# Routed experts on sorted blocks of chosen token rows instead of on every token

### What does this kernel compute?

```python
gate_probs = jax.nn.softmax(x @ gate_w.T, axis=-1)          # 16 experts
top_v, top_i = jax.lax.top_k(gate_probs, 4)
top_v = jax.nn.softmax(top_v, axis=-1)
combine = jnp.einsum('tk,tke->te', top_v, jax.nn.one_hot(top_i, 16))
routed = jnp.zeros_like(x)
for e in range(16):                                          # 128 -> 512 -> 128, exact gelu
    routed = routed + combine[:, e:e+1] * _mlp(x, re_w1[e], re_b1[e], re_w2[e], re_b2[e])
shared = (_mlp(x, se_w1[0], ...) + _mlp(x, se_w1[1], ...)) / 2
h = h + routed + shared
```

### What does the change do?

In the mix phase the kernel also stores the normalised rows in token order (`scr["xn"]`) and ranks every (token, chosen expert) pair within its group: products with a triangular matrix of ones count the earlier rows of the same expert, counts are rounded up to 128, and a scan gives each expert its first row. At most 16 + 15 = 31 blocks of 128 rows result; a table `owner` names each block's expert. In the tower GpSimd scatters each token's row to its four places in memory (16 indirect DMAs a group). Blocks are loaded back two at a time with their owner's first-layer weights and bias, transposed, put through the expert with products of 128 columns, and stored; 16 indirect gathers bring each token's four result rows back, and VectorE adds them with their weights. Only the second-layer weights of the routed experts stay resident. The routed blocks come first, in 16 steps, and the two shared experts after them, still on 512 columns. The result is summed in place, the two memory areas are cleared in the tokens phase, and some buffers share space.

```diff
+            sp.wait_ge(blank_done, ONE + 1)
+            for to in ("xs", "ys"):
+                for i in range(2 * ROWS // (16 * P)):
+                    sp.dma_start(scr[to][i * 16 * P:(i + 1) * 16 * P, :].rearrange("(p r) n -> p (r n)", p=P),
+                                 blank[:, :]).then_inc(blank_stored, 16)
...
+            of_tile = above[:, :, :].rearrange("p (g q) e -> p g q e", q=QT)
+            for q in range(QT):
+                dst = ps_l[q // 2][:, (q % 2) * G * E:(q % 2 + 1) * G * E]
+                nc.tensor.matmul(dst, before_me[:, :], of_tile[:, :, q, :], start=True, stop=(q == 0))
+                for r in range(q):
+                    nc.tensor.matmul(dst, all_ones[:, :], of_tile[:, :, r, :], start=False, stop=(r == q - 1))
+            for q in range(QT):
+                last = nc.tensor.matmul(ps_n[:, 0:G * E], all_ones[:, :], of_tile[:, :, q, :],
+                                        start=(q == 0), stop=(q == QT - 1))
+            last.then_inc(ranked, 1)
...
+            key, k8 = keep["key"], keep["k8"]
+            done(nc.vector.tensor_scalar(held[:, :], ps_n[:, 0:G * E], float(P - 1), None, ALU.add))
+            done(nc.vector.tensor_scalar(held2[:, :], held[:, :], -P, None, ALU.bitwise_and))
+            done(nc.vector.tensor_copy(padded[:, :], held2[:, :]))
+            done(nc.vector.tensor_tensor_scan(upto_e[:, :], flat(restart)[:, 0:G * E], padded[:, :], 0.0, ALU.mult, ALU.add))
+            done(nc.vector.tensor_tensor(first[:, :], upto_e[:, :], padded[:, :], ALU.subtract))
+            done(nc.vector.tensor_tensor(first[:, :], first[:, :], flat(ring), ALU.add))
+            by_tile = key[:, :, :].rearrange("p (g q) e -> p g q e", q=QT)
+            of_group = lambda x: x.rearrange("p (g e) -> p g e", e=E)
+            for q in range(QT):
+                last = nc.vector.tensor_tensor(by_tile[:, :, q, :], of_group(ps_l[q // 2][:, (q % 2) * G * E:(q % 2 + 1) * G * E]),
+                                               of_group(first[:, :]), ALU.add)
+            done(last)
+            done(nc.vector.scalar_tensor_tensor(out=flat(key), in0=flat(key), scalar=1.0, in1=flat(above),
+                                                op0=ALU.add, op1=ALU.mult))
+            for t in range(SEQ):
+                last = nc.vector.max(k8[:, t, :], key[:, t, :])
+            done(last)
+            done(nc.vector.tensor_scalar(keep["idx"][:, :, :], k8[:, :, 0:TOP], -1.0, None, ALU.add))
+            done(nc.vector.tensor_scalar(passed[:, :, :].rearrange("p g e -> p (g e)"), upto_e[:, :], edge[:, 0:1], None, ALU.is_le))
+            done(nc.vector.tensor_reduce(n_passed[:, :], passed[:, :, :], X, ALU.add))
+            nc.vector.tensor_scalar(owner[:, :], n_passed[:, :], float(E - 1), 2.0, ALU.min, ALU.add).then_inc(owner_done, 1)
...
-    S = E + SH
     FC = F // P
+    TOP = 4
+    NB = QT * TOP + E - 1
+    BS = (NB + 1) // 2
+    S = BS + SH
+    HD = NB + SH * FC
+    RING = 4
+    LEAD = 3
...
+            def block_step(k, s):
+                if s >= RING:
+                    wait_apart(sp, cst, sm["hid_done"], k * HD + 2 * (s - RING) + 2)
+                elif after_first(k):
+                    wait_apart(sp, cst, sm["hid_done"], (k - 1) * HD + min(2 * (s - RING + BS) + 2, NB))
+                wait_rows(sp, cst, sm["sent"], k + 1)
+                n = len(blocks(s))
+                sp.dma_start(xr[:, s % RING, 0:n, :], scr["xs"][ds(slot(k) + 2 * s * P, n * P), :]
+                             .rearrange("(b p) n -> p b n", p=P)).then_inc(block_in[s % RING], 16)
+                for b in blocks(s):
+                    e = sp.value_load(owner[0:1, ds((2 * s + b) * G + k, 1)], min_val=SH, max_val=S - 1)
+                    sp.dma_start(w1r[:, s % RING, b, :], d["w1b"][:, ds(e, 1), :].rearrange("p a n -> p (a n)")
+                                 ).then_inc(block_in[s % RING], 16)
+            def block_store(k, s):
+                wait_apart(sp, cst, sm["y_out"], k * BS + s + 1)
+                n = len(blocks(s))
+                sp.dma_start(scr["ys"][ds(slot(k) + 2 * s * P, n * P), :].rearrange("(b p) n -> p b n", p=P),
+                             ys[:, s % RING, 0:n, :]).then_inc(y_stored[s % RING], 16)
...
+            def send(j):
+                wait_apart(pool, cst, sm["xd_in"], j * 16 + 16)
+                if not isinstance(j, int) or j:
+                    wait_rows(pool, cst, sm["sent"], j)
+                nc.gpsimd.tensor_copy(idx_out[:, :].rearrange("p (t k) -> p t k", k=TOP),
+                                      idx[:, ds(j * QT, QT), :]).then_inc(sm["idx_sent"], 1)
+                wait_apart(pool, cst, sm["idx_sent"], j + 1)
+                wait_apart(pool, cst, sm["t_turned"], max(j - 1, 0) * BS if isinstance(j, int) else (j - 1) * BS)
+                for t in range(QT):
+                    for c in range(TOP):
+                        nc.gpsimd.indirect_dma_start(
+                            out=scr["xs"], out_offset=bass.IndirectOffsetOnAxis(ap=idx_out[:, t * TOP + c:t * TOP + c + 1], axis=0),
+                            in_=xd[:, t, :], in_offset=None).then_inc(sm["sent"], 16)
+            def fetch(j):
+                wait_apart(pool, cst, sm["merged"], j * TOP)
+                nc.gpsimd.tensor_copy(idx_back[:, :].rearrange("p (t k) -> p t k", k=TOP),
+                                      idx[:, ds(j * QT, QT), :]).then_inc(sm["idx_got"], 1)
+                wait_apart(pool, cst, sm["idx_got"], j + 1)
+                for i in range(RING):
+                    wait_apart(pool, cst, y_stored[i], j * (16 * (BS // RING)) + 16 * (BS // RING))
+                pool.wait_ge(sm["wk_done"], ONE + TOP)
+                for t in range(QT):
+                    for c in range(TOP):
+                        nc.gpsimd.indirect_dma_start(
+                            out=yg[:, t, c, :], out_offset=None, in_=scr["ys"],
+                            in_offset=bass.IndirectOffsetOnAxis(ap=idx_back[:, t * TOP + c:t * TOP + c + 1], axis=0),
+                        ).then_inc(sm["got"], 16)
...
+            def turn_rows(k, s):
+                pe.wait_ge(block_in[s % RING], landed(k, s))
+                pe.wait_ge(sm["x_turned"], ONE + k * BS + s)
+                if s in (1, 2) and after_first(k):
+                    pe.wait_ge(sm["y_added"], ONE + k * SH - 2 + s)
+                if s >= 3:
+                    pe.wait_ge(sm["y_out"], ONE + k * BS + s - 2)
+                elif s == 0 and after_first(k):
+                    pe.wait_ge(sm["y_out"], ONE + k * BS - 1)
+                bank = ps_y[(s - 1) % 2 if s else 0]
+                for b in blocks(s):
+                    last = tr(bank[:, 2 * P + b * P:3 * P + b * P], xr[:, s % RING, b, :], ident[:, :])
+                last.then_inc(sm["t_turned"], 1)
             def hidden(k, s):
-                if s == 0:
+                if s < BS:
+                    pe.wait_ge(sm["x_turned"], ONE + k * BS + s + 1)
+                    for b in blocks(s):
+                        n = 2 * s + b
+                        pe.wait_ge(sm["hid_done"], ONE + k * HD + max(n - 1, 0))
+                        for c in range(FC):
+                            last = mm(ps_h[n % 2][:, col(c)], w1r[:, s % RING, b, col(c)], xs[:, s % 2, col(b)],
+                                      start=True, stop=True)
+                        last.then_inc(sm["h_ready"], 1)
+                    return
+                j = s - BS
+                if j == 0:
                     pe.wait_ge(sm["xm_in"], ONE + k * 16 + 16)
                 for c in range(FC):
-                    n = s * FC + c
-                    pe.wait_ge(sm["hid_done"], ONE + k * (S * FC) + max(n - 1, 0))
-                    mm(ps_h[n % 2][:, :], w1[:, s, col(c)], xm[:, :], start=True, stop=True).then_inc(sm["h_ready"], 1)
+                    n = NB + j * FC + c
+                    pe.wait_ge(sm["hid_done"], ONE + k * HD + max(n - 1, 0))
+                    mm(ps_h[n % 2][:, :], w1[:, j, col(c)], xm[:, :], start=True, stop=True).then_inc(sm["h_ready"], 1)
             def expert_out(k, s, half):
+                if s < BS:
+                    if half not in blocks(s):
+                        return
+                    if half == 0:
+                        if s >= 2:
+                            pe.wait_ge(sm["y_out"], ONE + k * BS + s - 1)
+                        elif after_first(k):
+                            pe.wait_ge(sm["y_added"], ONE + k * SH - 1 + s)
+                    pe.wait_ge(sm["hid_done"], ONE + k * HD + 2 * s + half + 1)
+                    e = pe.value_load(owner[0:1, ds((2 * s + half) * G + k, 1)], min_val=SH, max_val=S - 1)
+                    for c in range(FC):
+                        last = mm(ps_y[s % 2][:, col(half)], hid[:, s % 2, c, col(half)],
+                                  w2[:, ds(e, 1), c, :].rearrange("p a n -> p (a n)"),
+                                  start=(c == 0), stop=(c == FC - 1))
```

(107 more changed lines are left out.)

195 lines of the change are left out of this document (147 added, 48 removed).

### What did one profiled run look like?

How to read it: one execution, slowest core, us unless ns; L and a number is a source line. 1 busy time by engine, 2 the same in 40 slices (tenths; PEclk the granted TensorE clock), 3 DMA queues, 4 the chain that set the end, 5 groups by cost and what they waited for, 6 DMA issues and landing times.

```text
span 4375.1 us, 80292 instructions
## 1 busy us (share of the span) xinstructions
PE 3848.0 (88%) x23296; PEld 2812.6 (64%) x23296; DVE 3353.2 (77%) x10101; ACT 2115.7 (48%) x4774; POOL 331.6 (8%) x559
## 2 busy tenths in 40 slices
PE   1699999659999999999999999999999999999753
PEld 0587888656667676766666676766666676766531
DVE  5677767341118888888888889898888889898999
ACT  2547546113455464645455464646455464646311
POOL 7211111110000000000000000000000000000000
PEclk9999999768999999999999999999999999999755
DMA  2232333640000000000000000000000000000000
GB/s 89 82 102 97 127 108 100 214 144 19 3 1 4 7 1 7 1 7 1 7 1 7 7 1 7 1 7 1 7 3 4 7 1 7 1 7 1 3 3 3
DMA packets 66760, 131.07 MB, mean 30 GB/s; under 512 B 7882, under 2 KB 18397, under 8 KB 64173
## 3 DMA queue, kind: packets, MB, share of 16 engines
q1 hardware_dynamic: 60381, 108.35, 7.5%
q0 software_dynamic: 3664, 13.67, 0.9%
q10 hardware_dynamic: 2304, 4.20, 0.2%
HBM read 92.63 MB, written 33.55 MB: 29 GB/s over the span
## 4 chain that ended last, share of the span: by engine, by line
PE 57%; DVE 7%; issue 6%; ACT 6%; DVEq 0%; ACTq 0%; POOL 0%; DMA 0%; SPq 0%; POOLq 0%
PE tow_ps_h L1117 23%; PE tow_ps_y L1126 17%; DVE tow_best L1608 3%; DVE tow_work L1614 3%; PE tow_ps_x L1164 3%; PE tow_ps_x L1184 3%; PE tow_ps_x L1233 2%; PE tow_ps_x L1173 1%; PE tow_ps_x L1257 1%; PE tow_ps_x L1224 1%; PE tow_ps_x L1216 1%; ACT tow_qk_n L1411 1%; ACT tow_p_s L1367 1%; PE tow_ps_x L1146 1%; PE tow_ps_x L1265 1%
## 5 line engine op out<-in xcount | busy, mean ns | idle before, releaser
L1359 ACT ACTIVATE tow_hid<-tow_ps_h,b 128x512 f32<-128x512 f32 x1152 | 787.7, 687 | 911.6 <-PE tow_ps_h L1117 898.2
L1117 PE MATMUL tow_ps_h<-tow_xm,w 128*128 128x512 f32 x2304 | 1152.4, 633 | 80.4 <-issue 37.9
L1126 PEld LDWEIGHTS tow_ps_y<-w,tow_hid 128*128 128x128 f32 x9216 | 1070.5, 192 | 64.2 <-issue 60.3
L1126 PE MATMUL tow_ps_y<-w,tow_hid 128*128 128x128 f32 x9216 | 1095.4, 275 | 0.0
L1614 DVE MATCH_REPLACE8 tow_work<-tow_best,tow_work 128x256 f32<-128x256 f32 (+1 forms) x1856 | 983.8, 537 | 0.0
L1608 DVE MAX8 tow_best<-tow_work 128x8 f32<-128x256 f32 (+1 forms) x1856 | 928.9, 542 | 0.7
L1117 PEld LDWEIGHTS tow_ps_h<-tow_xm,w 128*128 128x128 f32 x2304 | 391.5, 196 | 673.1 <-ACT tow_hid L1359 428.4
L1524 DVE SCALAR_TENSOR_TENSOR h<-tow_ps_y,comb,h 128x128 f32 (+1 forms) x1024 | 288.4, 343 | 268.6 <-PE tow_ps_y L1126 268.6
L1452 ACT COPY tow_ch_t<-tow_ps_x 128x512 f32<-128x512 f32 (+1 forms) x192 | 98.2, 512 | 280.4 <-PE tow_ps_x L1224 277.4
L477 ACT ACTIVATE att_p_s<-att_s_s,att_ntop 128x128 f32<-128x128 f32 x512 | 199.0, 390 | 20.1 <-DVE att_ntop L557 17.3
L1224 PE MATMUL tow_ps_x<-ident,tow_chosen 128*128 128x128 f32 x640 | 112.6, 294 | 90.1 <-DVE tow_chosen L1630 61.0
(11 more groups left out here) (196 smaller groups left out, 4874.2 us busy)
## 6 DMA issues: line engine op xcount, KB each, us to landing
att_rel_v<-in_pv SPq DMA_DIRECT2D x128, 256.0 KB, 2.9
att_xg<-scr_xt SPq DMA_DIRECT2D x64, 256.0 KB, 2.6
scr_o<-att_o_t SPq DMA_DIRECT2D x16, 1024.0 KB, 4.9
mix_og<-scr_o SPq DMA_DIRECT2D x16, 1024.0 KB, 6.1
w<-in_w POOLq DMA_DIRECT2D x18, 256.0 KB, 4.1
w<-in_w POOLq DMA_DIRECT2D x1, 4608.0 KB, 13.9
scr_h<-tok_h_out SPq DMA_DIRECT2D x16, 256.0 KB, 2.7
scr_xt<-tok_xt SPq DMA_DIRECT2D x16, 256.0 KB, 2.3
```

What stands on the lines that cost most here:

```text
L1117: mm(ps_h[n % 2][:, :], w1[:, s, col(c)], xm[:, :], start=True, stop=True).then_inc(sm["h_ready"], 1)
L1126: last = mm(ps_y[s % 2][:, col(t)], hid[:, s % 2, c, col(t)], w2[:, s, c, :], start=(c == 0), stop=(c == FC - 1))
L1359: nc.scalar.activation(hid[:, s % 2, c, :], ps_h[n % 2][:, :], ACT.Gelu, bias=b1[:, s, c:c + 1]).then_inc(sm["hid_done"], 1)
```

### How long did it take before?

| quantity | value |
|---|---|
| time, median of 3 runs | 4380.41 us (4375.85 to 4382.65) |
| span of the profiled execution | 4375.1 us |
| TensorE matmul busy | 3848.0 us (88%) |
| VectorE busy | 3353.2 us (77%) |
| ScalarE busy | 2115.7 us (48%) |
| GpSimd busy | 331.6 us (8%) |
| DMA | 131.07 MB, mean 30 GB/s |
| chain that ended last | TensorE 57%, VectorE 7%, ScalarE 6%, issue 6% |

### What did the forecast say?

TensorE was taken to bound the kernel before, VectorE the pass after. 4380 us less 463 (378 from fourteen passes, 85 from the first two) plus 84 added gave 4001, stated as 4010 us, range 3880 to 4190.

### Did it help?

New time over old: 0.9636, so faster.

The changed kernel takes 4217.93 us (median of 4 runs, 4214.47 to 4221.38) against 4381.07 us for the kernel before: a ratio of 0.9636, 95% interval 0.9624 to 0.9647. It is 163 us faster. The forecast was 4010 us with a range of 3880 to 4190, so the direction was right and the gain was under half of the one forecast.

What follows compares the result with a forecast made beforehand.

Steps and rivals of the forecast that it cites:

- TensorE bound the pass, with VectorE close behind: Steady loop of the kernel before: TensorE estimated at 184 us of work a pass, VectorE at 166, of about 192.
- TensorE fall to 124 us of work a pass: Tower pass: routed experts need about 59 us instead of 125, row transposes cost about 6, leaving TensorE some 124 us.
- VectorE to 150: Tower pass: scaled adds go from 64 to 16, so VectorE falls by 16.5 to about 150 us and bounds next.
- the slow case: Tower: owner loads and row waits stop TensorE over 2 us per block, clock falls; pass 195 us, kernel about 4450; slower 0.09.
- a pass at 165 us, 150 of VectorE's work and 15 of waits: Full tower passes: VectorE bounds at 165 us a pass, 27 less, so fourteen passes save 378 us.
- the first two passes, bound by TensorE, save 85 us: Start of the tower: the first two passes, 130 and about 180 us, save 85 us more.
- 84 us added on the path, with the last fetch: Outside the passes' savings: blanking stores, ranking, first scattered block's return and last fetch together add 84 us.
- The blanking stores: Ahead of the token stores: 8 MB of clearing stores add about 25 us on the path.
- the ranking: Before the tower: ranking the token and expert pairs adds 18 us on the path.
- the first block's way through memory: Start of the tower: 28 us until the first scattered block returns.
- The last fetch: End of the kernel: about 13 us added to the last 360 us of VectorE's selection, which stay.
- two steps hide the gathers: Tower pass: 16 gathers at 944 ns each are 15 us on GpSimd, nearly hidden by two expert steps.

### Why was the prediction partly right and its size wrong?

**Main cause of the measured outcome.** A full pass of the tower fell from 196.1 to 184.1 us, 168 us in 14 passes, because TensorE and VectorE were relieved together. In the kernel before, a cut of VectorE's adds alone, to the changed kernel's number, gave 3.2 us a pass; a cut of half the routed products alone gave 5.7; the two together gave 12.4, with no row going through memory. The first two passes gained another 46 us, and the start lost 50. Most of the rest of the forecast gain is missing because three tenths of the pass, the stretch with the attention's scores and exponentials (56.2 us before, 54.7 after), hardly got shorter. In it ScalarE's and TensorE's work wait for each other in one loop: with the changed kernel's ScalarE relieved there of 7 table loads the stretch fell to 45.8 us and the pass to 174.8, while three of four routed products left out there brought nothing (55.0 us), as the granted clock fell from 0.83 to 0.56.

**The forecast had TensorE bound the pass, with VectorE close behind: half right.** TensorE was busy 187.7 of 196.1 us, but half its routed products taken away gave only 5.7 us. Its high busy share was read as the bound; but other limits lay only a few us below it.

**The forecast had TensorE fall to 124 us of work a pass, VectorE to 150: both mis-sized.** TensorE measured 149.0. Its routed products took 72.7 us a pass, not 59, and its other work rose from 62.7 to 70.0 us, besides 6.3 for the transposes, as forecast; another 4 us lay in the starting value, 187.7 and not 184. The granted clock fell from 0.98 to 0.87 once the engine had gaps; I had priced the products at the clock of before and kept the lower clock for the slow case only. Sorted by the clock at each instruction, a routed product took 0.26 us at the full clock, not the 0.238 of the forecast, and 0.47 at the lower one, where 3 of 10 hidden products ran. By these prices, an estimate, some 5 of the 13.7 us are the price at the full clock and 8 to 9 the clock. In one pass of the changed kernel, in windows of 9.7 us (busy PE, PEld, DVE, ACT, POOL; clock):

```profile
2459.00:2468.70 9.70, 9.13 (x66) 8.44 (x66) 9.35 (x34) 4.68 (x15) 7.41 (x10) 1.00 0.58 168
2468.70:2478.40 9.70, 7.24 (x48) 6.82 (x47) 9.70 (x24) 6.61 (x22) 1.91 (x3) 0.82 0.36 100
2478.40:2488.10 9.70, 7.89 (x42) 6.76 (x42) 9.70 (x39) 5.10 (x12) 0.00 (x0) 0.82 0.25 71
2488.10:2497.80 9.70, 7.18 (x59) 6.37 (x57) 7.71 (x29) 6.53 (x25) 0.00 (x0) 1.00 0.20 54
2497.80:2507.50 9.70, 9.70 (x56) 8.88 (x54) 3.27 (x11) 6.13 (x19) 0.00 (x0) 0.65 0.15 43
2507.50:2517.20 9.70, 8.39 (x48) 7.24 (x48) 8.04 (x31) 7.34 (x23) 0.00 (x0) 0.74 0.31 83
```

TensorE is at clock 1.00 and busy 9.13 of 9.70 us; then it has gaps (7.24, 7.89, 7.18), and in the stretch behind it the mean clock is 0.65 and 0.74, between its levels of 0.5 (1.2 GHz) and 1 (2.4 GHz), while TensorE is busy 9.70 and 8.39 us. The Trainium skill, "TensorE: Matmul & The Clock Gate", section "What's actually happening", says that the throttled clock is the default and that activity releases it. By that rule, relief of TensorE pays back part of itself in speed; the trace agrees (0.98 to 0.87), and with three of four routed products left out in the stretch its busy time stayed at 47.1 us where it was 47.5, at clock 0.56.
VectorE measured 157.4. The starting value was 169.8, not 166, since I had read a pass of 192 us off a window where it was 196.1; and the cut was 12.4, not 16.5, since I multiplied counts by the mean of 343 ns, where the page's busy column (288.4 us for 1024 adds, 18.0 a pass; 72.8 us for 256, 4.6 a pass) already takes out their overlap. That is 13.4 us less of adds, of which 12.4 show in the engine's busy time.

```profile
L1849 DVE SCALAR_TENSOR_TENSOR h<-tow_yg,tow_wk,h 128x128 f32 (+1 forms) x256 | 72.8, 346 | 35.1 <-DMA tow_yg<-scr_ys,tow_idx_back 23.6 <-DVE h L1849 9.3
```

**The step that failed most: a pass at 165 us, 150 of VectorE's work and 15 of waits.** A pass took 184.1 us. VectorE waited 25.7 us of it, as much as before (26.1). The 15 us had no row behind them, and the forecast's own figures for the pass before (192 us, 166 of them VectorE's work) already left 26. I took the attention's waits as a rest that stays small. They are the surface of a loop: scores, row maximum, exponentials, transposes, copies, values, with the experts' products and activations and their table loads in the same in-order lists. With the divisions moved behind other work their wait fell from 139.1 to 8.9 us in 13 passes and came up at the row maxima (87.3 to 169.8), and the pass fell by 0.8 us only. Without 7 of the 8 table loads of a stretch the pass fell by 9.3 us, to 174.8; about half of it is the loads' own time in the loop, the rest came with a clock that rose from 0.83 to 0.91. Of the 19 us by which 165 was missed, 7 are VectorE's work and 12 its idle time (26.8 us, the waits and short gaps). Set against a pass of 196.1 us the saving was 12.0 us and not 27: 14 passes saved 168 us and not 378, and these 210 us are nearly the whole of the miss (4218 against 4010), the other two terms below nearly cancelling.
The Trainium skill, "ScalarE: Activation LUTs", section "What ACT_TABLE_LOAD costs", gives about 1283 ns for a load and about as much again for a drain. The trace agrees on the load (1283 ns in every row of means); the stretch shortened by 8.9 us for 7 loads, 1.27 us each with the gain in clock and 0.6 to 0.7 without it, so a second part of that size is not seen here.

**The forecast had the first two passes, bound by TensorE, save 85 us: 46.** The first came out 38 us shorter and the second 8. Here the gathered rows are on the path: at the end of each of the two passes VectorE stood idle for them, 12.65 and 10.64 us, just ahead of the sums and norm statistics that end the pass. The same wait at the last group is 0.31 us:

```profile
1163.37 4.67 DVE L1849 SCALAR_TENSOR_TENSOR h<-tow_yg,tow_wk,h 128x128 f32<-128x128 f32 x16 [12.65 <-DMA tow_yg<-scr_ys,tow_idx_back]
...
1328.95 1.14 DVE L1849 SCALAR_TENSOR_TENSOR h<-tow_yg,tow_wk,h 128x128 f32 x4 [10.64 <-DMA tow_yg<-scr_ys,tow_idx_back]
...
3907.66 4.66 DVE L1849 SCALAR_TENSOR_TENSOR h<-tow_yg,tow_wk,h 128x128 f32<-128x128 f32 x16 [0.31 <-DMA tow_yg<-scr_ys,tow_idx_back]
```

That is 23 of the 39 us missed. With half the routed products cut in the kernel before, and so no gather and none of the chain of a block (load, transpose, copy, product, activation), the two passes saved 82 us; what of the other 16 us this chain holds, and what the attention's loop in the second pass, was not tried.

**The forecast had 84 us added on the path, with the last fetch: measured 50.** The blanking stores, 25 us in the forecast with no row behind them, cost 0.7 us by the end of the first attention; up to the top-4 weights, where the rows are now stored too, 4 more were lost; the ranking took 14 (18 forecast); between the first addition of biases and the start of the tower 5 more were lost, a wait of VectorE for SyncE's start of the phase (5.45 us, where the kernel before has a wait of 0.33); the first block's way through memory took 26 (28 forecast). The last fetch (13 forecast) cost 0.3 us, and the end from group 15 on takes 299.6 and 299.9 us.

**Right:** in the 14 full passes two steps hide the gathers (VectorE waits 0.02 us a pass for them); the loads of the block's owner on TensorE, my reason for a slow case, do not stop it (a pass is 0.3 us shorter without them); the selection at the end stays.

**Open:** how long the stretch would be at a full clock. A try to keep the clock up with doubled products ahead of it left it at 0.83 and cost 5 us a pass. Single stretches with the changed kernel's instructions took 59.9 us at a clock of 0.72, 54.2 at 0.84 and 51.7 at 0.87. Open too is what TensorE's new idle time at the start of a pass costs: it waits 10.5 us there for the attention's normalised rows (146.5 us in 14 passes).

### What carries over to other kernels?

Where engines with in-order lists hand each other work, ask for each stretch of a pass which loop of waits paces it; work taken from one engine counts only in stretches where it alone sets the pace, and a change that relieves two engines at once may be worth more than both its parts. Price the work left on TensorE at the clock that its new gaps will grant, not at the clock of before. Where ScalarE stands in such a loop, table loads that alternate in every step are on the path although the engine is half idle: here 7 loads of 1.28 us fewer took 9.3 us off a pass, about half of it by way of TensorE's clock. To tell such a gain from that of the clock, compare stretches with the same granted clock.

### What did the runs show of the hardware that was not expected?

Taking three quarters of the routed products out of a stretch left TensorE's busy time there unchanged (47.5 and 47.1 us) with the granted clock down from 0.83 to 0.56; with ScalarE's table loads gone, the same cut made the kernel slower (ratio 0.9494 against 0.9318). The kernel that moves 374 MB has passes within 1 us of one that moves 131 MB and has both engines relieved by cuts (184.1 and 183.7 us), though its TensorE has 5.6 us less work. The same instructions took 47.8 us at a clock of 0.86 and 43.3 at 0.96. A wait that was moved in an engine's order came up elsewhere when another loop made it (226 us at two places before, 208 at three after).
